# LayerNorm gains, shifts and value biases put in after the transposition, and the low halves of five transpositions made on GpSimd

### What is the reference?

```python
# x: 64 graphs x 128 nodes x 256 features; adj: 64 x 128 x 128
# layer 0: transformer block
nx = (x - mu) * rsqrt(var + EPS) * ln1_g + ln1_b
q, k, v = nx @ wq + bq, nx @ wk + bk, nx @ wv + bv          # 8 heads of 32
attn = softmax(q @ k.T / sqrt(32) + bias_of(adj))
x1 = x + ((attn @ v) @ wo + bo)
n2 = LayerNorm(x1) * ln2_g + ln2_b
x = x1 + gelu(n2 @ w1 + b1) @ w2 + b2                       # 1024 wide inside
# layers 1 and 2: one head, x = LayerNorm(x + softmax(masked(q @ k.T)) @ x @ Wc)
# layer 3 ("L2_gnn"): 8 heads, q, k, v with biases; x = LayerNorm(x + (attn @ v) @ Wo + bo)
# layer 4 ("L3_gnn"): one head; x = LayerNorm(x + softmax(masked(x Wq (x Wk).T)) @ x Wv Wo + bo)
```

### What does the change do?

All five transpositions named above get a new step `T_full` on ScalarE: it copies PSUM to SBUF in fp32 (into `xn`, which is then free) and for four of them adds the shift or value bias and multiplies by the gain. It frees the PSUM bank. `T_hi` is then a copy from SBUF to SBUF on ScalarE and `T_rest` the subtraction on GpSimd. `T_lo` on VectorE stays for layers 1, 2 and 4. The steps `w_col`, `w_row` and `widen` go, and `w_mm` stays only for the two weight pairs of layer 4. The scratch of `bias` has a buffer of its own (`edge`), `neg_max` is doubled, the two filler matmuls ahead of each of the products of q0, k0 and v0 go, the ordering is given a cost for switching ScalarE's table, and `EARLIER` has other numbers, so that the order of all steps is another one.

```diff
+FULL = ("0", "0a", "0m", 3, "3a")
+SHIFT = {"0": "ln1_b", "0a": "bv0", "0m": "ln2_b", "3a": "bv3"}
...
     def split(s, l, *deps):
         t = op("T", s, l, 0, *deps)
+        if l in FULL:
+            full = op("T_full", s, l, 0, t, ("load_cols", 0, 0, 0) if l in SHIFT else None)
+            return op("T_rest", s, l, 0, op("T_hi", s, l, 0, full))
         hi = op("T_hi", s, l, 0, t)
...
-        if has_product(j):
-            mm = op("w_mm", j, c, 0, *between, *loads, ("load_cols", 0, 0, 0), consts, *([("widen", JOB["v" + name[1]], 0, 0)] if name in ROWED else []))
-        product = mm if isinstance(src, tuple) else None
+        product = op("w_mm", j, c, 0, *loads) if isinstance(src, tuple) else None
...
-    fillers, free = {op: 2 for op in ops if op[0] == "w_mm" and JOBS[op[1]][0] in ("q0", "k0", "v0")}, WARM
+    fillers, free = {}, WARM
...
-        neg_max = sb("neg_max", [P, B, H], F32)
+        neg_max = [sb(f"neg_max{n}", [P, B, H], F32) for n in range(2)]
...
+                elif name == "T_rest":
+                    pool.wait_ge(*hi_taken.at(("T_hi", s, l, 0)))
+                    nc.gpsimd.tensor_tensor(xT[s][:, 1], full(s), xT[s][:, 0].bitcast(F32), ALU.subtract).then_inc(rest_ready.sem, 1)
...
                 elif name == "T_hi":
                     u = ("T", s, l, 0)
-                    read(u)
-                    if l in GAIN:
-                        act.wait_ge(cols_in.sem, 16)
-                        for c in range(C):
-                            last = activation(xT[s][:, 0, c], halves(u)[:, c], ACT.Copy, scale=cols[GAIN[l]][:, c:c + 1])
-                        last.then_inc(hi_taken.sem, 1)
+                    if l in FULL:
+                        act.wait_ge(*emptied(u))
+                        activation(xT[s][:, 0], full(s), ACT.Copy).then_inc(hi_taken.sem, 1)
...
                 elif name == "T_full":
+                    u = ("T", s, l, 0)
+                    read(u)
+                    if l in SHIFT:
+                        if first_of["T_full", l] == op:
+                            act.wait_ge(cols_in.sem, 16)
+                        for c in range(C):
+                            gain = cols[GAIN[l]][:, c:c + 1] if l in GAIN else 1.0
+                            last = activation(full(s)[:, c], halves(u)[:, c], ACT.Identity, bias=cols[SHIFT[l]][:, c:c + 1], scale=gain)
+                        taken_by(u, last)
+                    elif l in FULL:
+                        taken_by(u, activation(full(s), halves(u), ACT.Copy))
...
                 elif name == "T_lo":
                     u = ("T", s, l, 0)
                     dve.wait_ge(*hi_taken.at(("T_hi", s, l, 0)))
-                    if l in GAIN:
-                        for c in range(C):
-                            last = V.scalar_tensor_tensor(out=xT[s][:, 1, c], in0=halves(u)[:, c], scalar=cols[GAIN[l]][:, c:c + 1],
-                                                          in1=xT[s][:, 0, c].bitcast(F32), op0=ALU.mult, op1=ALU.subtract)
-                        taken_by(u, last)
...
```

More of the change, by code:

```diff
@@ L101 @@
 STEP = {name: step for steps in STEPS.values() for name, step in steps.items()}
-STEP_IN = {("T_hi", "0"): (722, 825), ("T_hi", "0m"): (722, 825), ("T_lo", "0"): (790, 870), ("T_lo", "0m"): (790, 870),
+STEP_IN = {("T_full", "0"): (722, 825), ("T_full", "0m"): (722, 825), ("T_full", "0a"): (722, 825), ("T_full", "3a"): (722, 825),
+           ("T_hi", "0"): (524, 630), ("T_hi", "0m"): (524, 630), ("T_hi", "0a"): (524, 630), ("T_hi", "3a"): (524, 630), ("T_hi", 3): (524, 630),
            ("qk_out", 4): (490, 600), ("stats", 1): (1860, 1942), ("stats", 2): (1860, 1942), ("stats", 4): (1860, 1942),
            ("o_add", 0): (600, 680), ("o_add", 3): (600, 680), ("p_inv", 4): (70, 150), ("S1", 4): (888, 1053)}
-MOVED = {"load": 780, "load_adj": 450, "load_cols": 200, "load_rows": 5200, "w_load": 1600}
+MOVED = {"load": 1050, "load_adj": 500, "load_cols": 250, "load_rows": 5500, "w_load": 1050}
 HOP = {"SP": 100, "PE": 50, "ACT": 40, "DVE": 40, "POOL": 85}
-SHARED = {"bias": "DVE", "apply": "DVE", "rescale": "DVE", "widen": "DVE", "affine": "POOL", "add_row": "POOL", "v_low": "POOL",
-          "norm": "POOL", "h_lo": "POOL", "w_lo_pool": "POOL"}
+SHARED = {"bias": "DVE", "apply": "DVE", "rescale": "DVE", "affine": "POOL", "add_row": "POOL", "v_low": "POOL",
+          "norm": "POOL", "h_lo": "POOL", "w_lo_pool": "POOL",
+          "T_rest": "POOL"}
 TABLE_LOAD = 1300
@@ L118 @@
 PATIENCE = 20
[L120 to L127, removed]
@@ L128 @@
-EARLIER_IN = {(0, '0'): -20005, (0, '0a'): 89732, (0, '0m'): 48170, (0, '3a'): -40168, (0, 'mid'): -25433, (0, 0): 169493, (0, 1): 745611, (0, 2): 468185,
[5 rows of a table removed]
-EARLIER_AT = {('A', 1): 122774, ('O', 0): 1128440, ('O', 3): -321216, ('O_out', 0): 337024, ('O_out', 3): -6027, ('P', 0): -83924, ('P', 3): -31485,
[4 rows of a table removed]
[L139 to L161, removed]
-    ('w_load', 9): 1362, ('w_mm', 0): 132479, ('w_mm', 1): -187245, ('w_mm', 15): 29716, ('w_mm', 16): -21387, ('w_mm', 17): -3522, ('w_mm', 2):
-    -118919, ('w_mm', 3): -160862, ('w_mm', 4): -38053, ('w_row', 15): 52572, ('w_row', 3): -3505, ('widen', 14): -30247, ('widen', 2): 40220,
-    ('y', 0): 73515, ('y_add', 0): 42615, ('zeros', 0): -115294, ('zeros', 1): -3449}
@@ new lines @@
+SWITCH = 3000
+EARLIER = {'A': -49381, 'O': 7989, 'O_out': -266919, 'P': 194898, 'P1': -450906, 'P1_out': -59670, 'P_hi': -14398, 'P_lo': 223379, 'S': 278358, 'S1':
+    -148045, 'T': 39165, 'T_full': -10209, 'T_hi': 69026, 'T_lo': -180810, 'T_rest': 779711, 'add_row': -139028, 'affine': 1037, 'apply': 89689,
+    'bias': -78716, 'edges': 27336, 'exp': 352902, 'exp1': -19318, 'gelu': 266528, 'h': -25480, 'h_hi': -1831, 'h_lo': -87303, 'k_hi': 677,
+    'k_lo': -1609, 'load': 184839, 'load_adj': -716121, 'load_cols': 186024, 'load_rows': -1104857, 'mask': -71327, 'mask1': 55484, 'norm':
+    -24441, 'o': 28106, 'o_add': 218091, 'p_inv': 234498, 'q': -95574, 'q_hi': 202320, 'q_lo': -58106, 'qk': -464608, 'qk_out': -409114,
+    'rescale': -242851, 'rstd': -18701, 'stats': 29719, 'store': -257339, 'u': 41613, 'u_out': 66655, 'v': 8076, 'v_hi': -8762, 'v_low': -54778,
+    'v_mid': -71780, 'v_rest': -227191, 'w_hi': -424425, 'w_lo': -2233, 'w_lo_pool': 103314, 'w_load': -22629, 'w_mm': -1226866, 'y': 106633,
+    'y_add': 126483}
@@ new lines @@
+EARLIER_IN = {(0, '0'): 135999, (0, '0a'): 272483, (0, '0m'): 56670, (0, '3a'): -105078, (0, 'mid'): 87998, (0, 0): 349288, (0, 1): -10488, (0, 2):
[6 rows of a table added]
+EARLIER_AT = {('A', 1): 26026, ('A', 2): -876460, ('A', 4): 19840, ('O', 3): -141901, ('O_out', 0): -314494, ('O_out', 3): -26088, ('P', 0): 178303, ('P',
[3 rows of a table added]
+    ('T_full', '0'): 35012, ('T_full', '0a'): 76626, ('T_full', '0m'): 41620, ('T_full', 3): -13216, ('T_full', 4): -94981, ('T_hi', '0'):
+    -186655, ('T_hi', '0a'): -405955, ('T_hi', '0m'): -44531, ('T_hi', 1): 8125, ('T_hi', 2): -113585, ('T_hi', 3): 222026, ('T_hi', 4): -68938,
+    ('T_lo', 1): 40441, ('T_lo', 2): -8702, ('T_lo', 4): 49687, ('T_rest', '0'): 69308, ('T_rest', '0a'): 48749, ('T_rest', '3a'): 28317,
+    ('T_rest', 3): 22190, ('add_row', 3): 39430, ('add_row', 4): 238015, ('affine', 3): -75467, ('apply', '0'): 33583, ('apply', 'mid'): 119141,
+    ('apply', 3): -3871, ('bias', 0): 3985, ('consts', 0): -4877, ('edges', 0): -982387, ('exp', 0): -92627, ('exp', 3): 11599, ('exp1', 1):
+    9635, ('exp1', 2): 54494, ('exp1', 4): 39227, ('gelu', 0): 4336, ('h', 0): -649541, ('h_hi', 0): -209457, ('h_lo', 0): -88, ('k', 0): 69333,
+    ('k_hi', 0): -239319, ('k_hi', 3): -159920, ('k_lo', 0): -23482, ('k_lo', 3): 16060, ('load', 0): -157057, ('load_adj', 0): 65303,
+    ('load_cols', 0): -65724, ('load_rows', 0): 9484, ('mask', 0): 1784, ('mask', 3): 137943, ('mask1', 1): 96203, ('mask1', 2): -4806,
+    ('mask1', 4): -5019, ('norm', 0): 54249, ('norm', 3): -62550, ('o', 0): -27015, ('o', 3): 5115, ('o_add', 0): 57096, ('o_add', 3): 12785,
+    ('o_add', 4): -12460, ('p_inv', 1): 138061, ('p_inv', 2): -108713, ('p_inv', 4): -1743, ('q', 0): -127055, ('q', 3): 143087, ('q_hi', 0):
+    -57572, ('q_hi', 3): 51325, ('q_lo', 0): 38137, ('q_lo', 3): -178776, ('qk', 2): -8899, ('qk_out', 1): 4744, ('qk_out', 2): -9910,
+    ('qk_out', 4): -70802, ('rescale', 1): 53404, ('rescale', 2): 9659, ('rescale', 4): 5493, ('rstd', '0'): -58888, ('rstd', 'mid'): 80752,
+    ('rstd', 1): -22651, ('rstd', 2): 16460, ('rstd', 3): -18418, ('rstd', 4): -2914, ('stats', '0'): 384411, ('stats', 'mid'): 207, ('stats',
+    1): 67737, ('stats', 2): -264594, ('stats', 3): 15395, ('stats', 4): 60539, ('store', 4): -30975, ('u', 1): -12855, ('u', 2): -62402, ('u',
+    4): 24528, ('u_out', 1): 22159, ('u_out', 2): -88730, ('v', 0): -83405, ('v', 3): -180438, ('v_hi', 0): -92673, ('v_hi', 3): -91885,
```

(137 more changed lines are left out.)

33 lines of the change are left out of this document (5 added, 28 removed), and 22 rows, old and new, of tables (EARLIER_AT, EARLIER_IN, STEPS).

### What does the profiler show before the change?

One profiled execution on the slowest core, in us unless ns is written; L12 is line 12 of the kernel. 1 busy time (PEld: TensorE's weight loads), 2 busy tenths in 40 slices (PEclk: granted clock), 3 DMA queues, 4 the chain that ended last, 5 costly groups with the idle time before them and its releaser, 6 DMA issues.

```text
span 266.6 us, 6392 instructions; the slowest of 8 cores (260.6 to 266.7 us)
## 1 busy us (share of the span) xinstructions
PE 243.2 (91%) x2292; PEld 231.0 (87%) x2292; DVE 214.8 (81%) x771; ACT 168.4 (63%) x425; POOL 114.6 (43%) x111
## 2 busy tenths in 40 slices
PE   5798989898989999999999999999997899899890
PEld 5688989797989999899999999998996799889780
DVE  3468995899999886893651489999999999999965
ACT  1346952877878795847749969645478678444530
POOL 2403293758487650673403312115381311675711
PEclk9779775998999999999999999999999999999996
DMA  4991021224321100000000000010000000001012
GB/s 134 313 234 46 27 82 48 72 65 131 104 54 49 39 5 0 2 0 2 0 2 0 2 2 0 2 42 0 1 2 0 2 2 2 2 2 39 4 36 79
DMA packets 10654, 10.90 MB, mean 41 GB/s; under 512 B 768, under 2 KB 10496, under 8 KB 10496
## 3 DMA queue, kind: packets, MB, share of 16 engines
q1 hardware_dynamic: 10624, 10.50, 13.8%
HBM read 9.45 MB, written 1.05 MB: 39 GB/s over the span
## 4 chain that ended last, share of the span: by engine, by line
PE 55%; DVE 30%; ACT 4%; issue 4%; DMA 3%; POOL 1%; SPq 1%; POOLq 0%; DVEq 0%
PE bank L716 11%; PE bank L717 11%; PE bank L718 11%; PE bank L823 4%; DVE bank L1042 4%; PE bank L796 3%; DVE p L1038 3%; PE bank L829 3%; DMA stage<-in_L_gnn_wq 3%; DVE x L1123 3%; DVE stats L1099 3%; PE bank L908 2%; DVE xn L1117 2%; DVE xn L1164 2%; PE bank L891 2%
## 5 line engine op out<-in xcount | busy, mean ns | idle before, releaser
L1042 DVE CUSTOM_DVE_ANT_0 bank<-bank,bias 128x128 f32<-128x128 f32 x152 | 39.1, 320 | 6.8 <-PE bank L891 4.7
L674 POOL TENSOR_TENSOR rstd<-var_eps,minus_half 128x2 f32<-128x2 f32 x24 | 19.0, 791 | 54.0 <-DVE var_eps L1105 53.1
L973 ACT ACTIVATE e<-bank,neg_max 128x128 f32<-128x128 f32 x128 | 35.6, 404 | 8.3 <-DVE neg_max L1042 8.3
L707 POOL TENSOR_TENSOR hT<-h,hT 128x512 fp32r<-128x512 f32 x16 | 21.0, 1316 | 23.4 <-ACT hT L997 23.4
L694 POOL TENSOR_TENSOR x<-x,rows_all 128x512 f32<-128x512 f32 x16 | 20.5, 1284 | 16.1 <-PE bank L796 7.5
L758 PE MATMUL bank<-ident 128*128 128x128 f32 x124 | 20.5, 311 | 6.1 <-ACT e L973 1.9
L716 PE MATMUL bank<-xT,w_w 128*128 128x256 f32 x80 | 23.6, 295 | 0.4 <-DVE xT L1038 0.4
L758 PEld LDWEIGHTS bank<-ident 128*128 128x128 f32 x124 | 17.5, 216 | 7.3 <-ACT e L973 2.3
L1099 DVE BATCH_NORM_STATS2 stats<-x 128x6 f32<-128x256 f32 x48 | 17.9, 415 | 7.3 <-DMA x<-in_x 7.0
L718 PE MATMUL bank<-xT,w_w 128*128 128x256 f32 x80 | 22.4, 281 | 0.0
L717 PE MATMUL bank<-xT,w_w 128*128 128x256 f32 x80 | 22.4, 280 | 0.0
(11 more groups left out here) (128 smaller groups left out, 866.6 us busy)
## 6 DMA issues: line engine op xcount, KB each, us to landing
stage<-in_L_gnn_w SPq DMA_DIRECT2D x8, 256.0 KB, 3.4
rows_all<-in_rows SPq DMA_DIRECT2D x1, 1536.0 KB, 11.6
x<-in_x SPq DMA_DIRECT2D x4, 256.0 KB, 9.6
out<-x SPq DMA_DIRECT2D x4, 256.0 KB, 2.2
adj<-in_adj SPq DMA_DIRECT2D x4, 128.0 KB, 8.5
stage<-in_L_gnn_WcT SPq DMA_DIRECT2D x2, 256.0 KB, 2.6
stage<-in_L_gnn_Wo SPq DMA_DIRECT2D x2, 256.0 KB, 2.8
stage<-in_L_gnn_wk SPq DMA_DIRECT2D x1, 256.0 KB, 5.3
```

Of the source, the lines that this page charges most:

```text
L707: nc.gpsimd.tensor_tensor(hT[g][:, 1], h32[g][:, :], hT[g][:, 0].bitcast(F32), ALU.subtract).then_inc(h_ready.sem, 1)
L973: last = activation(e[:, item(s, l, i) % E_RING, g, :], by_block(u)[:, g], ACT.Exp, scale=-1.0, bias=neg_max[:, b, n:n + 1])
L1042: return V.tensor_tensor_reduce(out=scores, in0=scores, in1=mask, op0=ALU.add, op1=ALU.min, scale=-scale, scalar=GREATEST, accum_out=neg)
```

### How long did it take before?

| | before |
|---|---|
| time, median of 3 runs | 270.87 us (268.77 to 271.41) |
| the profiled execution's own time | 268.88 us |
| span of its slowest core | 266.6 us |
| spans of the eight cores | 260.6 to 266.7 us |
| TensorE matmul busy | 243.2 us (91%) |
| VectorE busy | 214.8 us (81%) |
| ScalarE busy | 168.4 us (63%) |
| GpSimd busy | 114.6 us (43%) |
| the chain that ended last, by engine | PE 55%, DVE 30%, ACT 4% |

### Faster or slower?

Run time went down by 3.1%.

The kernel after the change takes 261.41 us (median of 4 runs, 260.53 to 262.64), against 270.78 us before: a ratio of 0.9686, with a 95% interval of 0.9649 to 0.9723. That is 9.4 us less. Some executions of these kernels show the cores of one die at a lower granted clock than the others and take longer; they are left out of the times here unless a passage says otherwise. The slowest core's span went from 266.6 to 260.8 us in the profiled executions, and the median span of the eight cores from 266.1 to 258.1 us.

The account below looks back on a forecast made before the run. TensorE was taken to bound the middle, TensorE and VectorE by turns the first 60 us, with VectorE as good as full in layer 3's attention. -6.8 - 4 - 3 + 6, about -7.8 us, gave 263 us, 8 times in 10 between 257 and 270.

Parts of the forecast that it names:

- Step 1: First 60 us: shift products (8.2%) and value-bias products (3.1%) leave the chain of waits, gaining 6.8 us.
- Step 2: VectorE: twenty low parts leave, gaining 4 us in layer 3 and 3 us in layer 0 and small bias steps.
- step 3: Transposition to product: longer way, some 26 us over twenty, 6 us exposed, above all in first and last 20 us.
- ScalarE was said to have room: On ScalarE: it gets 16 us more work and has room for it.
- the case in which the streams don't cover the longer way: GpSimd's in-order queue: half of 26 us exposed, VectorE's relief brings nothing, about 275 us; over 1% slower: 0.11.

### Why was the prediction right, and where its sum was off?

The prediction was 263 us with a range of 257 to 270 us; the kernel took 261.4 us. The direction and nearly the whole size were right. The main cause of the gain is the removal of the small products of shifts and biases with the weights at the start, with the small VectorE steps around them: with these alone left out, the kernel before took 264.9 us instead of 270.3, 5.3 us less. The other 3.5 us (264.9 to 261.4; the full 9.4 us are counted from 270.8 us, measured in another series) come from the new way of splitting and the new order of steps together, and neither gives them alone: the new split in the old order took 280.6 us, and the old split in the new order 271.5 us. Two buffers that came with the new order (the doubled `neg_max` and the scratch `edge`) were in no run tested by themselves.

Step 1, the products: said to be 6.8 us, their share of the chain of waits in the first 60 us. Measured: 5.3 us, of which 4.2 us were won by the first GELU, and the small VectorE steps around the products are in that figure. So the mechanism was right and the term at least 1.5 us too large. When a piece goes out of a chain of waits, the next longest way takes over. Here that was most likely VectorE, which was busy for 18.3 of the 20 us from 20 to 40 us also without the products; this is read from the profile and not tested.

Step 2, the relief of VectorE by twenty subtractions: said to be 4 us in layer 3 and 3 us in layer 0 and the small steps. With the subtractions alone given back to VectorE the changed kernel took 268.5 and 269.0 us, 7.1 and 7.6 us more; by the medians over the cores it was 5.9 us. The growth came at the places that the prediction had named: 1.8 us by the end of layer 0, 3.3 us more by the last sum of layer 3 (5.1 - 1.8), 0.8 us behind it. This step held in sum. As a forecast of where the kernel gets faster it did not: from the end of layer 0 to the last sum of layer 3 the changed kernel takes 88.4 us and the one before 86.2, so the longer way of step 3 and the new order together cost more there than the relief gives.

Step 3, the longer way from a transposition to its product: said to be 26 us over twenty transpositions, 6 us of it exposed, above all in the first and last 20 us. In the changed kernel TensorE waited 3.7 us for the subtraction itself, in two waits. With 3.5 us left over once the products are gone and 7.1 to 7.6 us for the relief, everything else costs about 4 us net, so 6 us was near. But that is a balance of two larger parts. Set against the kernel without the products, by the medians over the cores, the changed one is 7.9 us ahead at the end of layer 0 (152.2 to 144.3), of which the relief explains only 1.8; behind layer 0 it loses 4.7 us of that again (7.9 - 3.2), though the relief is worth 4.1 us there. So some 6 us of gain in layer 0 come from elsewhere (the new order, the buffers or the clock; which of them stays open), and the longer way and the new order cost nearly 9 us behind it, most of it in layers 1 to 3 and not in the last 20 us. That the sum came out near 6 us is in part luck, and so is the total: step 1 had 1.5 us too much gain, step 3 some 2 us too much cost.

ScalarE was said to have room. It got 9.6 us more in all and was full from 60 to 80 us (19.97 of 20 us, 15.4 before); no run shows what that cost.

What the prediction had not weighed is how much step 3 hangs on the order. It named the case in which the streams don't cover the longer way, and gave it 275 us. In the old order of steps this case comes true and more: 280.6 us, 15.6 us above the same order with the old split. TensorE waited nine times for GpSimd's subtraction, 7.7 us in all against 3.5 us for the low parts with the old split, and GpSimd stood 24.5 us with a subtraction in front that ScalarE had not fed, against 15.6 us in the changed kernel. The change escapes it with another order, in which the steps are placed with the new split's times (and with its two buffers).

The last stretch, behind layer 3's last sum, takes 25.4 us against 23.7 before; TensorE is busy for 13.2 of the last 21 us there, and few streams are left to cover a wait. No run takes this part apart.

The clock of TensorE was no part of the prediction. From 40 to 60 us seven of the eight cores before had a granted clock of 0.82 to 0.92, here core 2 and core 1, the one with the full clock:

```profile
40.00:60.00 20.00, 18.38 (x214) 16.48 (x210) 15.89 (x68) 12.65 (x36) 10.73 (x10) 0.86 0.26 68
40.00:60.00 20.00, 17.75 (x213) 16.07 (x212) 19.15 (x85) 16.45 (x46) 15.26 (x15) 1.00 0.29 81
```

After, all eight had 1.00 there; without the products it was 0.86 to 0.98. In the kernel before, core 1 ended at 260.6 us and the others at 264.2 to 266.7, so the clock may be worth several microseconds on a core. It does not explain the gain, though. In 18 executions before, 4 without the products and 4 after, the cores with a mean granted clock of 0.973 to 0.990 have a median span of 265.2 us before (27 cores), 260.9 us without the products (13) and 258.0 us after (30). At a like clock the change is still worth 7.2 of the 8.3 us by which the medians of all cores differ (266.3 to 258.0), and 2.9 us are left between the kernel without the products and the changed one. A mean over the span doesn't say where a core was slow, so this bounds the clock's part at about a microsecond only roughly.

### What carries over to other kernels?

Moving work from a full engine to an idle one can pay even where the idle engine is twice as slow (here 1.31 us instead of 0.68 us for a subtraction, and 7 us of the kernel's time), but the order of the other steps has to be made with the new durations; the whole new split, put into the old order, looks like a loss of 15 us. Size the removal of a piece of the critical chain by the next way through the same stretch, not by its share alone. Price a relief and the longer way that pays for it in the same stretch: here the relief was worth 3.3 us between layer 0 and layer 3's last sum, and the kernel still got slower there by 2.2 us. When an instruction takes several times its median, look at what runs on the other engines in the same moments before blaming the schedule.

### What did the runs show of the hardware?

VectorE's normalisation instruction (tensor_scalar, SBUF to SBUF, 128x256 fp32) takes very different times:

```profile
L1077 DVE TENSOR_SCALAR xn<-x,mean_var,rstd x24: 387/407/1537, 5.5 to 239.5; 128x256 f32<-128x256 f32 x24
```

That is the kernel after: 407 ns in the median and 1537 ns at the longest; in the kernel before it was 408 and 1473 ns. With the new split in the old order two of them lasted 2.77 us together, beside two GpSimd instructions of 1.28 and 1.34 us. The Trainium skill, page "GPSIMD Engine Reference", section "1. Specifications", says that GpSimd's SBUF interfaces are shared with VectorE, with contention for VectorE instructions in a 2-port mode or with two SBUF inputs; this timeline agrees, by about 2 us for that pair. VectorE's instructions that read PSUM, such as the fp16 low parts (669 to 692 ns over all 32 of them after), show no such spread.

A GpSimd step beside VectorE can therefore cost VectorE time as well. On the slowest cores of two profiled executions (core 2 before, core 5 after), the three normalisation forms from SBUF took 37.8 us before (12.8 + 11.6 + 13.4) and 40.2 after (14.6 + 14.4 + 11.2), and the four steps that make the adjacency bias 5.6 (1.1 + 1.1 + 1.7 + 1.7) and 8.7 (1.2 + 2.2 + 2.7 + 2.6): 5.5 us more for the same work. Some smaller forms got shorter, above all those that write `var_eps` (9.0 to 7.5 us) and `has_edge` (3.5 to 2.0). The low parts of the transpositions fell by 15.1 us (16.4 + 6.9 before, 8.2 after), the second of these rows in the kernel before being

```profile
L1131 DVE SCALAR_TENSOR_TENSOR xT<-bank,cols_all,xT 128x256 fp32r<-128x256 f32 x16 | 6.9, 474 | 3.0 <-ACT xT L947 3.0
```

and 2.8 us of small bias steps went, yet VectorE's busy time fell by only 12.6 us (215.5 to 202.9, both from the rows of the trace; the page before has 214.8). The longer instructions are part of the difference. That they are longer because of the shared interface is argued from the timeline above, not shown for each instruction, and the rows don't close the balance to the last microsecond.
